# Quantized activations turned by DMA transposes on SP's queue instead of TensorE transposes through PSUM

## The edit

z_parts and h_parts are each transposed by one DMA on SP's queue straight into zT and hT, with semaphores zT_ready and hT_ready. SP issues the h turn, then the z turn, first in each step, ahead of the rest of its order. The TensorE turns E1, E2 and B, ScalarE's copies of them and the f16 identity go away; zT and hT are laid out part by part, and GpSimd waits for the transposes of two tiles before when it overwrites the parts.

```diff
         if self.ffn(s - 3):
-            own += ["E1", "E2"]
+            own.append("E1")
...
+            def turn_h(st):
+                if st.has("E1"):
+                    n = st.number("E1")
+                    sp.wait_ge(h_ready, ((st.n("E1") + 1) * 2).value)
+                    sp.sem_inc(turns, 1)
+                    if n >= 2:
+                        sp.wait_ge(mix_full, st.earlier("E", 2).after("mix", "E").value)
+                        sp.sem_inc(turns, 1)
+                    sp.dma_start_transpose(hT[:, n % 2, :, :, :].rearrange("p q c t -> p (q c) t"),
+                                           h_parts[:, n % 2, :, :].rearrange("p q f -> p (q f)")).then_inc(hT_ready, 16)
+            def turn_z(st):
+                if st.has("B"):
+                    n = st.number("B")
+                    sp.wait_ge(z_ready, ((st.n("B") + 1) * 2).value)
+                    sp.sem_inc(turns, 1)
+                    if n >= 2:
+                        sp.wait_ge(up_full, ((st.n("B") + -1) * NCH).value)
+                        sp.sem_inc(turns, 1)
+                    sp.dma_start_transpose(zT[:, n % 2, :, :, :].rearrange("p q c t -> p (q c) t"),
+                                           z_parts[:, n % 2, :, :].rearrange("p q f -> p (q f)")).then_inc(zT_ready, 16)
             def step(st):
+                turn_h(st)
+                turn_z(st)
                 stack(st, 0, 1)
                 stack(st, 1, 0)
...
# GpSimd
+                    if st.number("B") >= 2:
+                        pool.wait_ge(zT_ready, ((st.n("B") + -1) * 16).value)
                     rescale(z_parts[:, st.number("B") % 2, :, :], ...)
...
+                    if n >= 2:
+                        pool.wait_ge(hT_ready, ((st.n("D") + -1) * 16).value)
                     rescale(h_parts[:, n % 2, :, :], ...)
...
# TensorE
-                        pe.wait_ge(tra_free, (st.n("tra", "B") + 1).value)
+                        pe.wait_ge(zT_ready, ((st.n("C") + 1) * 16).value)
...
-                    pe.wait_ge(trb_free, (st.n("trb", "E1") + 1).value)
+                    pe.wait_ge(hT_ready, ((st.n("E") + 1) * 16).value)
...
-                    turn_parts(st, "E1", "trb", h_parts[:, n % 2, :, :], range(4))
-                    turn_parts(st, "E2", "tra", h_parts[:, n % 2, :, :], range(4, KF))
...
-                    turn_parts(st, "B", "tra", z_parts[:, st.number("B") % 2, :, :], range(KD))
...
# ScalarE
-                    both(st, "E1", "trb", trb_full, trb_free, hT[:, n % 2, 0:4, :, :], blocks(trb16, 4))
-                    both(st, "E2", "tra", tra_full, tra_free, hT[:, n % 2, 4:KF, :, :], blocks(tra16, KF - 4))
...
-                    both(st, "B", "tra", tra_full, tra_free, zT[:, n % 2, :, :, :], blocks(tra16, KD))
```

More of the change, by code:

```diff
@@ L147 @@
     SHARED = {
-        "B": "tra", "E2": "tra", "G": "tra", "OPT": "tra",
-        "E1": "trb", "OT": "trb", "M": "trb",
+        "G": "tra", "OPT": "tra", "OT": "trb", "M": "trb",
         "E": "mix", "Q0": "mix", "K0": "mix", "V0": "mix", "V1": "mix", "Q1": "mix", "K1": "mix", "OP": "mix",
@@ L248, in macaron_kernel @@
         z_parts = sb("z_parts", [P, 2, 2, D], F16)
-        zT = sb("zT", [P, 2, KD, 2, P], F16)
+        zT = sb("zT", [P, 2, 2, KD, P], F16)
         silu = sb("silu", [P, 2, CH])
@@ L257, in macaron_kernel @@
         h_parts = sb("h_parts", [P, 2, 2, FPAD], F16)
-        hT = sb("hT", [P, 2, KF, 2, P], F16)
+        hT = sb("hT", [P, 2, 2, KF, P], F16)
         bn = sb("bn", [P, 2, 6])
@@ L299, in macaron_kernel @@
         ident_bf = sb("ident_bf", [P, P], BF16)
-        ident_16 = sb("ident_16", [P, P], F16)
         mask_q = sb("mask_q", [P, P], BF16)
@@ L317, in macaron_kernel @@
         trb = psum("trb", [P, 512])
-        tra16, trb16 = (bank[:, :].bitcast(F16) for bank in (tra, trb))
         mix = psum("mix", [P, 512])
@@ L349, in macaron_kernel @@
         h_lifted, h_mag, h_ready = sem("h_lifted"), sem("h_mag"), sem("h_ready")
+        zT_ready, hT_ready, turns = sem("zT_ready"), sem("hT_ready"), sem("turns")
         stacked = [sem("stacked0"), sem("stacked1")]
@@ L406, in _ @@
                 sp.dma_start(x_in[:, t, :], x[0, t * P:(t + 1) * P, :]).then_inc(x_loaded[t], 16)
-            sp.wait_ge(made, 12)
+            sp.wait_ge(made, 11)
             def settle():
-                sp.wait_ge(made, 12)
+                sp.wait_ge(made, 11)
             def stack(st, half, a):
@@ L464, in _ @@
             blank = [(ident[:, :], 0.0), (ident_bf[:, :], 0.0), (mask_q[:, :], 0.0), (mask_k[:, :], 0.0), (eps, 1e-5),
-                     (neg_half, -0.5), (q_rows[64:KR, :, :], 0.0), (k_rows[64:KR, :, :], 256.0), (h_parts[:, :, :, :], 0.0), (ident_16[:, :], 0.0),
+                     (neg_half, -0.5), (q_rows[64:KR, :, :], 0.0), (k_rows[64:KR, :, :], 256.0), (h_parts[:, :, :, :], 0.0),
                      (v_aug[:, :, :, :, :], 0.0), (v_aug[:, :, :, :, DH:DH + 1], 1.0)]
@@ L471, in _ @@
             for n, (ap, compare, fill, along, across) in enumerate((
-                    (ident, ALU.not_equal, 1.0, -1, 1), (ident_16, ALU.not_equal, 1.0, -1, 1), (ident_bf, ALU.not_equal, 1.0, -1, 1),
+                    (ident, ALU.not_equal, 1.0, -1, 1), (ident_bf, ALU.not_equal, 1.0, -1, 1),
                     (mask_q, ALU.is_ge, -1e30, -1, 1), (mask_k, ALU.is_ge, -1e30, 1, -1))):
@@ L522, in _ @@
         def _(pe):
-            pe.wait_ge(drawn, 5)
+            pe.wait_ge(drawn, 4)
             pe.wait_ge(w_all, 1)
@@ L587, in turn_over @@
                 last.then_inc(tra_full if bank == "tra" else trb_full, 1)
[L589 to L595, removed]
             def qk(st, half, a):
@@ L630, in gate @@
                         pe.wait_ge(exp_done, (st.n("S2") * 5 + (4 + u)).value)
-                    products((g_bank, s2_bank)[u][:, 0:CH], lambda c, a, k: zT[:, n % 2, c, a, :],
+                    products((g_bank, s2_bank)[u][:, 0:CH], lambda c, a, k: zT[:, n % 2, a, c, :],
                              lambda c, b, k: wg_p[:, c, b, u * CH:(u + 1) * CH], KD).then_inc(gate_full, 1)
@@ L640, in up @@
                         pe.wait_ge(s1_max, (st.n("S1") * 5 + (4 + u)).value)
-                    products((u_bank, s1_bank)[u][:, 0:CH], lambda c, a, k: zT[:, n % 2, c, a, :],
+                    products((u_bank, s1_bank)[u][:, 0:CH], lambda c, a, k: zT[:, n % 2, a, c, :],
                              lambda c, b, k: wu_p[:, c, b, u * CH:(u + 1) * CH], KD).then_inc(up_full, 1)
@@ L668, in down @@
                 if c0 == 0:
-                    pe.wait_ge(trb_free, (st.n("trb", "E1") + 1).value)
+                    pe.wait_ge(hT_ready, ((st.n("E") + 1) * 16).value)
                     pe.wait_ge(mix_free, st.n("mix", "E").value)
-                if c0 < KF - 2 < c1 or c0 == KF - 2:
-                    pe.wait_ge(tra_free, (st.n("tra", "E2") + 1).value)
                 for c in range(c0, c1):
                     for p, (a, b) in enumerate(PARTS):
-                        last = pe.matmul(mix[:, 0:D], hT[0:f_rows[c], n % 2, c, a, :], wd_p[0:f_rows[c], c, b, :],
+                        last = pe.matmul(mix[:, 0:D], hT[0:f_rows[c], n % 2, a, c, :], wd_p[0:f_rows[c], c, b, :],
                                          start=(c == 0 and p == 0), stop=(c == KF - 1 and p == 2))
@@ L690, in step @@
                 i, j = st.i, st.j
-                n = st.number("E1") if st.has("E1") else 0
                 values(st, 0)
                 by_query(st, 0)
-                if st.has("E1"):
-                    pe.wait_ge(h_ready, ((st.n("E1") + 1) * 2).value)
-                    turn_parts(st, "E1", "trb", h_parts[:, n % 2, :, :], range(4))
-                    turn_parts(st, "E2", "tra", h_parts[:, n % 2, :, :], range(4, KF))
                 by_key(st, 0)
@@ L720, in step @@
                     turn_over(st, "OT", "trb", oT_un[:, :], range(TILES))
-                if st.has("B"):
-                    pe.wait_ge(z_ready, ((st.n("B") + 1) * 2).value)
-                    turn_parts(st, "B", "tra", z_parts[:, st.number("B") % 2, :, :], range(KD))
                 by_key(st, 3)
@@ L784, in exp_unit @@
                 act.activation(probs[:, q % 4, u, :], (s2_bank, g_bank)[u % 2][:, :], ACT.Exp, scale=score_mul).then_inc(exp_done, 1)
[L786 to L792, removed]
             def two_d(ap, n):
```

## The computation

```python
def fp4_quant_dequant(x):                       # blocks of 16 along the last dim
    scale = jnp.maximum(jnp.max(jnp.abs(xb), axis=-1, keepdims=True) / 6.0, 1e-12)
    idx = jnp.searchsorted(_MID, jnp.abs(xb / scale))
    return (_GRID[idx] * jnp.sign(xb / scale) * scale).reshape(shape)
...
def _L0_ffn_ref(x, w_gate, w_up, w_down):       # 256 -> 704 -> 256
    gate = fp4_linear(x, w_gate)                # fp4_linear quantizes both operands
    y = fp4_linear(x, w_up)
    return fp4_linear(jax.nn.silu(gate) * y, w_down)
...
x = x + 0.5 * _L0_ffn_ref(_layernorm(x), w_gate, w_up, w_down)
x = x + _L0_attn_ref(_layernorm(x), W_Q, W_K, W_V, W_o)
x = x + 0.5 * _L0_ffn_ref(_layernorm(x), w_gate, w_up, w_down)
```

## The kernel as it stood

| | |
|---|---|
| time, median of 3 | 4328.86 us |
| profiled execution, its span | 4327.2 us |
| TensorE matmul busy | 3723.6 us (86%) |
| VectorE busy | 3614.5 us (84%) |
| ScalarE busy | 2843.9 us (66%) |
| GpSimd busy | 1930.9 us (45%) |
| DMA, SP's queue | 138.55 MB, 14.5% of 16 engines |
| chain that ended last | PE 62%, DVE 12%, issue 11%, ACT 9%, POOL 4%, DMA 1% |

### One profiled run, no edit

The page is one execution under the profiler, slowest core; times in us unless marked ns, Lnnn a source line. Parts: engine busy times, 40 slices in busy tenths (PEclk is TensorE's granted clock), DMA queues, the critical chain, the costliest instruction groups (busy, mean ns, idle before and its releaser), DMA issues.

```text
span 4327.2 us, 99674 instructions
## 1 busy us (share of the span) xinstructions
PE 3723.6 (86%) x30756; PEld 2360.9 (55%) x30756; DVE 3614.5 (84%) x10322; ACT 2843.9 (66%) x4652; POOL 1930.9 (45%) x2326
## 2 busy tenths in 40 slices
PE   1688988989889898888999898898989989889886
PEld 0345555555555555555555555555555555555553
DVE  6668888888888888888888888888888888888875
ACT  2356666766667666666767676676666777676663
POOL 2324444444444444444444444444444444444423
PEclk9789999999999999999999999999999999999997
DMA  1111111111111111111111111111111111111110
GB/s 35 30 31 32 31 33 40 39 39 25 40 24 39 40 39 32 31 31 34 39 39 39 26 39 24 40 39 39 26 37 25 39 39 40 33 32 34 24 37 9
DMA packets 140813, 145.43 MB, mean 34 GB/s; under 512 B 22880, under 2 KB 123616, under 8 KB 140256
## 3 DMA queue, kind: packets, MB, share of 16 engines
q1 hardware_dynamic: 140256, 138.55, 14.5%
HBM read 87.10 MB, written 50.33 MB: 32 GB/s over the span
## 4 chain that ended last, share of the span: by engine, by line
PE 62%; DVE 12%; issue 11%; ACT 9%; POOL 4%; DMA 1%; DVEq 1%; ACTq 0%; SPq 0%; POOLq 0%
PE mix L675 12%; PE pv_bank L658 7%; PE mix L539 7%; PE g_bank L539 5%; PE s_bank L539 4%; PE s_bank L559 4%; PE s_bank L577 4%; PE trb L594 3%; PE tra L594 2%; PE g_bank L577 2%; PE u_bank L559 2%; PE u_bank L539 2%; ACT hT L789 2%; DVE s_max L997 2%; PE s_bank L578 1%
## 5 line engine op out<-in xcount | busy, mean ns | idle before, releaser
L997 DVE TENSOR_REDUCE s_max<-s_bank 128x1 f32<-128x256 f32 (+3 forms) x1280 | 559.2, 470 | 103.8 <-PE s_bank L560 98.6
L675 PE MATMUL mix<-wd_p,hT 128*128 128x256 f16 (+1 forms) x4608 | 633.3, 279 | 6.4 <-ACT hT L789 3.4
L483 POOL TENSOR_TENSOR rstd<-mean_var,cst 128x1 f32<-128x1 f32 x384 | 146.7, 382 | 1033.6 <-DVE mean_var L1099 887.6
L784 ACT ACTIVATE probs<-s_bank,cst 128x512 f32<-128x512 f32 x768 | 533.4, 695 | 102.3 <-PE s_bank L578 99.7
L675 PEld LDWEIGHTS mix<-wd_p,hT 128*128 128x128 f16 (+1 forms) x4608 | 415.3, 99 | 146.4 <-issue 60.4
L997 DVE TENSOR_REDUCE s_max<-u_bank 128x1 f32<-128x128 f32 (+2 forms) x768 | 368.6, 508 | 147.1 <-PE u_bank L560 146.6
L502 POOL TENSOR_TENSOR h_scaled<-h,h_rec 128x704 f32<-128x704 f32 x256 | 354.7, 1386 | 272.5 <-DVE h_rec L1062 271.8
L559 PE MATMUL s_bank<-k_rows,q_rows 66*128 66x256 f16 (+3 forms) x1280 | 349.2, 314 | 127.7 <-DVE h L1011 69.6
L490 POOL TENSOR_TENSOR h_parts<-h_q,h_mul_hi 128x704 f16<-128x704 f16 x256 | 364.1, 1422 | 203.6 <-DVE h_mul_lo L1130 203.6
L490 POOL TENSOR_TENSOR z_parts<-z_q,z_mul_hi 128x256 f16<-128x256 f16 x256 | 157.5, 615 | 576.1 <-DVE z_mul_lo L1047 576.1
L658 PE MATMUL pv_bank<-probs,v_aug 128*32 128x512 f32 (+3 forms) x4096 | 386.1, 449 | 32.2 <-issue 32.2
(11 more groups left out here) (199 smaller groups left out, 9995.6 us busy)
## 6 DMA issues: line engine op xcount, KB each, us to landing
q_rows<-bounce SPq DMA_DIRECT2D x256, 128.0 KB, 3.7
k_rows<-bounce SPq DMA_DIRECT2D x256, 128.0 KB, 3.7
x_in<-in_L_attn_x_dram SPq DMA_DIRECT2D x128, 128.0 KB, 2.0
bounce<-q_parts SPq DMA_DIRECT2D x64, 256.0 KB, 2.1
bounce<-k_parts SPq DMA_DIRECT2D x64, 256.0 KB, 2.1
out_dram<-y_out SPq DMA_DIRECT2D x128, 128.0 KB, 2.3
q_rows<-m_hi SPq DMA_DIRECT2D x256, 2.0 KB
q_rows<-m_lo SPq DMA_DIRECT2D x256, 2.0 KB
```

The lines of the kernel that those rows point to most:

```text
L675: last = pe.matmul(mix[:, 0:D], hT[0:f_rows[c], n % 2, c, a, :], wd_p[0:f_rows[c], c, b, :], start=(c == 0 and p == 0), stop=(c == KF - 1 ...
L784: act.activation(probs[:, q % 4, u, :], (s2_bank, g_bank)[u % 2][:, :], ACT.Exp, scale=score_mul).then_inc(exp_done, 1)
L997: last = dve.tensor_reduce(s_max[:, n % 2, TILES * a + i:TILES * a + i + 1], (s1_bank, u_bank)[u % 2][:, at:at + (i + 1) * P], X_AXIS, ALU ...
```

## Forecast, written ahead of the run

The prediction took TensorE as setting the pace, VectorE close behind. About +180 us for waits in every tile, up to +250 us behind restackings and perhaps 300 us taken back gave 4450 us, slower, range 4140 to 5000.

## On the chip

Run time went up by 4.0%.

The changed kernel takes 4499.41 us (median of 3 runs, 4492.97 to 4503.11): 1.0395 times the time of before, 95% interval 1.0376 to 1.0414. It is slower.

The account below looks back on a forecast made before the run.

Parts of the forecast that it names:

- 4 us more in 64 steps, up to +250 us: SP's queue, two of eight steps: the transpose queues behind the Q or K restacking, some 4 us more, up to +250 us.
- +180 us for a wait in every tile: Before the down products: a 7 us h transfer makes TensorE wait 2.3 us a tile against 1.66 saved, about +180 us.
- -300 us for ScalarE's relief and waits that merely move: Whole kernel: ScalarE losing its copies, and waits that only move, take back perhaps 300 us.
- The transfer in every step: h's DMA transpose on SP's queue: estimated 3.2 to 11.1 us by size, likeliest about 7.
- The slack: Between h_parts and the first down product: 6.35 us, about 4.7 us remaining once the h transposes are removed.
- The condition for the other side: h transfer landing within about 4 us, inside the slack: removed TensorE and ScalarE work shows, time about 4150 us.
- The gain of TensorE time: Sixteen transposes per token tile: 424.0 us of TensorE removed, 150 to 350 us credited if transfers are never waited for.
- VectorE as the floor: VectorE, busy 3614.5 us: its busy time is a floor, so not all TensorE time removed can come back.
- Traffic as the cause: Follow-up rival, whole kernel: the transposes' own traffic, DMA busy 30.4% against 14.5%, slows everything; no chance given.

## Looking back

### Why the prediction was right, and which of its steps were not

**The main cause.** SP's queue is in order, and in two steps of every eight the h transpose stands behind the restacking of K1 or Q0, with its trip through DRAM. In one such step of the trace it goes out 5.10 us after h_parts is ready, lands 5.68 us later instead of 3.3, and TensorE idles for 4.43 us before the down products (the products with w_down); the two steps take 21.24 and 20.79 us on average where they took 15.01 and 17.68. With nothing but those two restackings issued behind the h turn, the kernel took 4272.66 us instead of 4499.41: 227 us, more than the 171 us by which the change is slower. The forecast of slower, 4450 us in 4140 to 5000, held, and this was one of its terms (4 us more in 64 steps, up to +250 us), named with its mechanism and about its size.

**The closeness of the number: luck in part.** The other two terms of the sum were +180 us for a wait in every tile, which the runs don't show, and -300 us for ScalarE's relief and waits that merely move. Together they are -120 us; with the restackings behind the h turn the kernel was 54 us faster than before. The two errors went opposite ways, and so 4450 came near 4499.41. What ScalarE's relief gave by itself was not tested.

**The transfer in every step: wrong.** The forecast gave h 7 us to land, by size between a plain and a piecewise transfer, and from it a wait of 2.3 us in every tile, +180 us net. h lands in 3.3 us and z in 2.5, next to the forecast's own lower bound of 3.2 for h, and in the six steps without a restacking ahead TensorE doesn't wait for hT at all. The Trainium skill, "Advanced Engine Details and Errata", section "X-Bar Transpose (TRN2)", says that on this chip transposing DMAs are as fast as regular ones. The trace nearly agrees: z's transpose takes 2.5 us, a plain load of x of the same 128 KB 2.1.

**The slack: made too small.** The forecast took 1.66 us, a tile's share of the 424.0 us, out of the 6.35 us between h_parts and the first down product, and left 4.7. The 424.0 are busy times of groups that overlap with their neighbours'; by themselves the transposes held 229.8 us, 0.90 a tile. In the six steps the mean went from 6.89 to 6.08 us, and the lowest of the six is 5.18, while the transfer took 4.1 us at most on average in any of them.

**The condition for the other side: wrong.** The forecast said that the kernel would be faster, about 4150 us, if h landed within 4 us. It did, and the kernel was slower: when the transfer starts counts as well. Even with the restackings behind the h turn it took 4272.66 us. The Trainium skill, "DMA: Bandwidth & Descriptors", section "Rules for kernel authors", advises to issue a DMA early and to wait on its semaphore late. Here that is so in the six steps where the issue comes about 0.2 us after the data and nothing waits; in the other two the queue is held by an earlier wait, the issue comes 5.1 and 6.3 us after the data on average, and TensorE waits.

**The gain of TensorE time: mis-sized.** The forecast counted 424.0 us of TensorE work as removed and credited 150 to 350 us if nothing waited for the transfers, with VectorE as the floor. With the two restackings behind the h turn the kernel was 54 us faster than before. Only 229.8 us were the transposes' alone. Of these, 89.5 us went back because the other matmuls then cover 3583.3 us instead of 3493.8, at a mean granted clock of 0.908 instead of 0.940, and 88.2 us became idle time, with waits that are new or longer: 60.4 us for zT, 61.5 for k_rows (32.6 before), 44.3 for hT in the first and last batches. The remaining 52.1 us are what the profiled span shows. That the clock fell because the transposes' work was missing is shown: with them put back unused in that kernel the clock was 0.940 again, the other matmuls covered 3502.7 us, and the time rose by 117 us, though the waits for zT and k_rows stayed. VectorE as the floor was not tested.

**Clock and wait together.** The wait costs twice. In the step of the 4.43 us of idling the clock is at 0.50, 1.2 GHz, while TensorE idles and for 5 us of work after, and eighteen down products take 4.33 us instead of the 2.39 of the step before it. The Trainium skill, "TensorE: Matmul & The Clock Gate", section "What's actually happening", says that a clock gate follows how busy TensorE has been recently. The trace agrees: 1.00 in 8 us that are busy throughout, 0.50 in a stretch with 0.57 of 5 us busy and in the 5 us of work behind it, 0.97 in the 5 us of work after those.

**Traffic as the cause: excluded.** The same bytes are moved at 4499.41 and at 4272.66 us. With both transposes added to the kernel before and read by nobody, six of eight steps kept their lengths within 0.07 us; the 73 us that it cost stand in the wait for k_rows (108.5 us against 32.6), because K0's restacking had come behind the z turn and its store to DRAM went out 1.64 us later.

**Left open.** With h alone moved the kernel took 4595.57 us, 96 more than with h and z. Some 66 of them stand where SP branches back at the end of the loop's body, ahead of the h turn: SP's next instruction came 3.5 to 4.1 us later there, against 0.26 to 0.29 with both moved, 13 times. Why it did so in that kernel, and the other 30 us, the runs don't show.

### What to carry to other kernels

Before a job is moved to a DMA queue, write down that queue's order for a whole period of the loop and look at what stands before the new transfer when its data are ready; a wait inside the queue (here a bounce through DRAM) holds everything behind it. Put the transfer with the nearest deadline first: K1's rows are needed two steps later, Q0's in the next step and hT in the same one, and putting the h turn ahead of both was worth 227 us. Count TensorE time taken away as gain only after two questions: how much of it the engine spent on that work alone (here 229.8 of 424.0 us, since busy times of neighbouring groups overlap), and what the granted clock will do with the gaps.

### What the runs showed of the hardware that was not expected

A DMA transpose of 128x1536 f16 from SBUF to SBUF lands 3.3 us after the start of its issue, one of 128x512 2.5 (medians of 256). Issuing the first takes SP 1.43 us, against 0.35 us for the plain store of k_parts to DRAM. TensorE transposes that nothing used, 203.8 us of TensorE's time by themselves, cost only 117 us, since the granted clock rose with them from 0.908 to 0.940 and the other matmuls got 80.6 us shorter. And a branch of SP's at the end of a loop's body was followed by 3.5 to 4.1 us without an instruction in one kernel, with h alone moved, and by 0.3 us or less in the kernel before and in the changed one.
